# Cross-attention and feed-forward block on one core: first scores moved into the projection rounds, convolution bias moved to ScalarE

### Which function is being tuned?

```python
# attention: keys and values come from ctx, queries from layernorm(x)
q, k, v = split_heads(ln(x) @ Wq + bq), split_heads(ctx @ Wk + bk), split_heads(ctx @ Wv + bv)
_, idx = top_k(norm(q, axis=-1), L // 2)          # 64 of 128 tokens of each head
q, k, v = (take_along_axis(a, idx[..., None], 2) for a in (q, k, v))
context = softmax(q @ k.T / sqrt(8)) @ v
full = zeros(...).at[..., idx, :].set(context)    # tokens that were not chosen stay zero
x = x + merge_heads(full) @ Wo + bo
# feed-forward: both linear layers quantise tokens to 8 bits and weights to -1, 0, 1
h = bit_linear(ln(x), w1)
h = silu(depthwise_conv1d(h, conv_w) + conv_b)    # 3 taps along the tokens
x = x + bit_linear(h, w2)
```

### What was edited?

- The 16 s-units of group 0 and their maxima are placed in the last three projection rounds (4, 6 and 6 units); their maxima are turned at the end of rounds 6 and 7, and moved by DMA ahead of the loads of the last two groups' operands. Stage 2 then begins with the s-units of group 1 beside the t-units of group 0. PSUM banks are dealt out anew for this.
- The fourth set's token choice goes beside the units of that first step of stage 2, as do the masks for the queries and the scales of the weights.
- In a projection round VectorE takes the moments of the next group, the values and the next group's normalised tokens first, and the token choice after them; GpSimd clears a group's operands once that group's tokens are normalised.
- The value bias has a load and a semaphore of its own on SyncE's queue; before, it was the last load of ScalarE's queue, and both ScalarE and VectorE waited for all of that queue's loads.
- The convolution's bias: ScalarE copies it into a bank (`seed`) after each SiLU, and the taps add to it. The bf16 product of each convolution and its preparation on GpSimd go. Four products ahead of stage 3 write the banks once, and four seeds follow.

The core of the diff:

```diff
...
+    FIRST = {5: (0, 4), 6: (4, 10), 7: (10, 16)}
...
+        psX, psC, psQ, psK, psV = bank[0:5]
+        psN = bank[5][:, 0:128]
+        psW = bank[4][:, 0:2]
+        nmbank = bank[5][:, :].bitcast(BF16)[:, 768:1024]
+        pvbank, natbank, tbank, mbank, sbank = bank[0], bank[1], bank[2:4], bank[4], bank[6:8]
...
+            sp.dma_start(bv_r[:, :, :], bv.partition_broadcast(128).unsqueeze(1).broadcast_to([128, G, D]))\
+                .then_inc(S["bv_in"], 16)
...
-                if g == 5:
-                    ones_rows(0, 4)
+                if g == 3:
+                    ones_rows(0, 2)
+                if g == NG - 1:
+                    move_max(sp, 0)
...
             store_parts(NG - 1)
+            move_max(sp, 1)
+
             load_products(NG - 2)
-            ones_rows(4, 3)
-            for p in range(2):
-                move_max(sp, p)
-
+            ones_rows(2, 5)
...
                 inv_std(S["var_ok"], S["rstd_ok"], g + 1)
+
+                pool.wait_ge(S["xn_ok"], g + 1)
                 clear(g)
...
-            act.dma_start(bv_r[:, :, :], bv.partition_broadcast(128).unsqueeze(1).broadcast_to([128, G, D]))\
-                .then_inc(S["b_in"], 16)
...
+                if g == NG - 2:
+                    maxima(0)
             low(NG - 1)
+            maxima(1)
             projections_over(act)
...
-            attend(0, None)
...
+            def seed(f, b):
+
+                act.activation(ybank[b][:, :], bias_all[:, :], ACT.Copy).then_inc(S["seed_ok"], 1)
+
+            def silu_seed(f, u, b):
+                silu(f, u, b)
+                act.wait_ge(S["z_ok"], G * f + b + 1)
+                seed(f + 1, b)
...
+            for b in range(G):
+                act.wait_ge(S["flags_ok"], b + 1)
+                if b == 0:
+                    act.wait_ge(S["cw_in"], 32)
+                seed(0, b)
...
+            tokens(1)
+            dve.wait_ge(S["bv_in"], 16)
             for g in range(1, NG):
-                tokens(g)
+                if g + 1 < NG:
+                    moments(g + 1)
                 values(g - 1)
                 if g + 1 < NG:
-                    moments(g + 1)
+                    tokens(g + 1)
+                if g % 2 == 0:
+                    select_begin((g - 2) // 2)
+
+                for n in range(*FIRST.get(g, (0, 0))):
+                    maximum(0, n)
+                    if n == 7:
+                        split(0)
                 if g % 2 == 0:
                     m = (g - 2) // 2
-                    select_begin(m)
                     for i in range(3):
...
+            select_begin(NSETS - 1)
+            split(1)
...
             m = NSETS - 1
-            last_set = {0: lambda: select_begin(m), 9: lambda: select_end(m)}
+
+            def weight_scales():
+                dve.wait_ge(S["wabs_ps"], 1)
+                chain(dve.tensor_scalar(wabs[:, :], psW, 1.0 / (HID * D), SMALLEST, ALU.mult, ALU.max))
+                chain(dve.reciprocal(wsc[:, :], wabs[:, :]))
+                chain(dve.reciprocal(winv[:, :], wsc[:, :]))
+
+            beside = {2: lambda: query_masks(0, NSETS - 1), 12: lambda: weight_scales(), 15: lambda: select_end(m)}
             for i in range(ROUNDS):
-                last_set[1 + i] = lambda i=i: select_round(m, i)
-
-            def query_masks():
-                dve.wait_ge(S["m_ps"], NSETS)
-                dve.tensor_copy(mask_all[:, :].rearrange("p (g b h) -> p g b h", g=NG, b=G),
-                                psW[:, :].rearrange("p (g h b) -> p g b h", g=NG, b=G)).then_inc(S["mask_ok"], 1)
-            last_set[13] = query_masks
-
-            dve.memset(pvbank[:, :], 0.0).then_inc(S["pv_clear"], 1)
-            attend(0, None, last_set)
-            projections_over(dve)
-            dve.wait_ge(S["mask_ok"], 1)
-            for s in range(1, NG):
+                beside[4 + i] = lambda i=i: select_round(m, i)
+            attend(1, 0, beside)
+            attend(2, 1)
+            attend(3, 2, {3: lambda: query_masks(NSETS - 1, NSETS)})
+            for s in range(4, NG):
...
+            def first_scores(n0, n1):
+
+                if n0 == 0:
+                    pe.wait_ge(prod_in[0], PROD)
+                    pe.wait_ge(mask_in[0], 32)
+                    pe.wait_ge(ones_in[0], 16)
+                for n in range(n0, n1):
+                    for last in s_unit(0, n):
+                        pass
+                    last.then_inc(S["s_done"], 1)
...
+                    squares(g - 1)
...
+                if g in FIRST:
+                    first_scores(FIRST[g][0], FIRST[g][0] + 2)
                 if g == 0:
                     pe.wait_ge(S["const_b"], 2)
                 pe.wait_ge(S["sq_ok"], g + 1)
                 less(psQ, qkp[g][:, 1, 0, :], (S["qhi_ok"], g + 1), S["q_less1"])
                 less(psK, qkp[g][:, 0, 0, :], (S["khi_ok"], g + 1), S["k_less1"])
-                if g == 6:
-                    pe.wait_ge(S["w_step"], 2)
-                    pe.matmul(psW[:, 0:2], ones[:, :], wabs[:, :], start=True, stop=True).then_inc(S["wabs_ps"], 1)
+                if g in FIRST:
+                    first_scores(FIRST[g][0] + 2, FIRST[g][1])
+                if g == NG - 2:
+                    pe.wait_ge(S["top_step"], SEL * (NSETS - 2) + 1)
+                    turn_max(0)
...
             less_middle(NG - 1)
             squares(NG - 1)
-
-
-            def s_unit(s, n):
-                b, half, q4 = n // 4, n % 2, n % 4 // 2
-                N = UNITS * s + n
-                if N >= SRING:
-                    pe.wait_ge(S["max_ok"], N - SRING + 1)
-                else:
-                    pe.wait_ge(S["cT_sb" if N else "xT_sb"], NG)
-                rows, c = slice(64 * half, 64 * half + 64), slice(b * T, (b + 1) * T)
-                for i in range(4):
-                    k = 2 * i + q4
-                    yield pe.matmul(sbank[N % SRING][:, i * T:(i + 1) * T], qop[s][rows, k, c], kop[s][rows, k, c],
-                                    start=True, stop=True)
+            pe.wait_ge(S["top_step"], SEL * (NSETS - 1) + 1)
+            turn_max(1)
...
-                if not (isinstance(f, int) and f < 1):
-                    pe.wait_ge(S["z_ok"], G * (f - 1) + b + 1)
-                pe.matmul(ybank[b][:, :], ones_b[:, :], bias_rows[:, :], start=True, stop=False)
+
+                pe.wait_ge(S["seed_ok"], G * f + b + 1)
                 for tap in range(TAPS):
                     last = pe.matmul(ybank[b][:, :], xqT[u][:, b, tap:tap + T], w1t[:, tap, :],
-                                     start=False, stop=(tap == TAPS - 1))
+                                     start=False, stop=(tap == TAPS - 1), skip_group_check=True)
                 last.then_inc(S["y_ps"], 1)
...
+            for b in range(G):
+                pe.matmul(ybank[b][:, :], ident_b[:, :], w2t[:, :, :].rearrange("p c k -> p (c k)"), start=True, stop=True)\
+                    .then_inc(S["flags_ok"], 1)
...
```

More of the change, by code:

```diff
@@ L44, in xattn_ffn_kernel @@
     CHUNKS = 4
-    UNUSED = 96
+    UNUSED = 96 + 320
+    FIRST = {5: (0, 4), 6: (4, 10), 7: (10, 16)}
     ctx_g = ctx_in.rearrange("(g b) t d -> g t b d", b=G)
@@ L83, in xattn_ffn_kernel @@
         nmb = [sb(f"nmb{i}", [128, 2, 2, H], BF16) for i in range(2)]
+        nmT = [sb(f"nmT{i}", [2 * H, 2 * T], BF16) for i in range(2)]
         stats = sb("stats", [128, G, 6], F32)
@@ L131, in xattn_ffn_kernel @@
         parked = op_most[:, NG - 2, :, :, :].rearrange("p f k t -> p (f k) t")
+        wq_sb, wk_sb = [parked[:, 12 + i, :].bitcast(F32)[:, 0:D] for i in range(2)]
         qkp = [parked[:, 6 * (g - 2):6 * (g - 1), :].rearrange("p (f a) t -> p f a t", f=2) if g in (2, 3)
@@ L137, in xattn_ffn_kernel @@
         ctx = whole
-        bias_left = sb("bias_left", [TAPS, HID], F32)
-        bias_part = [sb(f"bias_part{i}", [TAPS, HID], BF16) for i in range(3)]
         wtmp = sb("wtmp", [128, 512], F32)
@@ L321, in clear @@
                     if g == NG - 2:
+                        pool.wait_ge(S["wp_ok"], 4)
                         for early in (2, 3):
@@ L363, in _ @@
             mask_rows(NSETS - 2)
-            xbo(0)
+            for g in range(3):
+                xbo(g)
             mask_rows(NSETS - 1)
-            for g in range(1, NG):
+            for g in range(3, NG):
                 xbo(g)
@@ L389, in _ @@
                         .then_inc(S["wtap_ok"], 1)
[L392 to L414, removed]
             for g in range(3):
@@ L439, in low, with maxima @@
                 act.activation(qkp[g][:, 0, 2, :], psK[:, :], ACT.Identity, bias=bk_c[:, 0:1]).then_inc(S["klo_ok"], 1)
+            def maxima(p):
+                act.wait_ge(S["nm_ps"], p + 1)
+                if p >= 2:
+                    wait_moved(act, p - 2)
+                act.activation(nmT[p % 2][:, :], nmbank[0:2 * H, 0:2 * T], ACT.Copy).then_inc(S["nm_ok"], 1)
             def stage1(g):
@@ L451, in stage1 @@
                 else:
```

(128 more changed lines are left out.)

63 lines of the change are left out of this document (19 added, 44 removed).

### What does the profiler show before the change?

The page is one execution under the profiler, slowest core; times in us unless marked ns, Lnnn a source line. Parts: engine busy times, 40 slices in busy tenths (PEclk is TensorE's granted clock), DMA queues, the critical chain, the costliest instruction groups (busy, mean ns, idle before and its releaser), DMA issues.

```text
span 352.3 us, 8336 instructions
## 1 busy us (share of the span) xinstructions
PE 291.3 (83%) x3018; PEld 174.0 (49%) x3030; DVE 257.6 (73%) x806; ACT 198.9 (56%) x375; POOL 95.7 (27%) x144
## 2 busy tenths in 40 slices
PE   0886867575629798999999999689999999999953
PEld 0464544353315455566656666444555555455432
DVE  7345858646897789999999996646977977973642
ACT  1375756352017576888788788422655545546542
POOL 7555855540380599700000001110100101100000
PEclk9989898988557899999999999969999999999995
DMA  7458999999503400000000000000010110010001
GB/s 184 76 140 234 268 266 257 289 331 365 198 0 85 104 4 5 7 5 6 5 6 7 4 4 5 3 0 2 0 30 1 32 30 0 30 30 4 30 30 30
DMA packets 25537, 27.32 MB, mean 78 GB/s; under 512 B 2953, under 2 KB 23817, under 8 KB 23948
## 3 DMA queue, kind: packets, MB, share of 16 engines
q1 hardware_dynamic: 24172, 26.43, 26.1%
q10 hardware_dynamic: 816, 0.26, 1.0%
q0 software_dynamic: 512, 0.13, 0.2%
HBM read 17.90 MB, written 8.39 MB: 75 GB/s over the span
## 4 chain that ended last, share of the span: by engine, by line
PE 56%; DVE 14%; SPq 10%; DMA 7%; ACT 6%; issue 5%; ACTq 1%; DVEq 0%
PE bank L1136 24%; PE bank L983 7%; PE bank L1012 7%; DVE negmax L690 5%; PE bank L901 5%; SPq L258 5%; DMA scr<-qkp 4%; DMA bv_r<-in_L_xattn_bv_dram 3%; PE bank L1050 2%; PE bank L1156 2%; PE bank L1146 2%; DVE nmb L698 2%; DVE ctxn L717 2%; PE bank L1134 1%; SPq L218 1%
## 5 line engine op out<-in xcount | busy, mean ns | idle before, releaser
L690 DVE TENSOR_REDUCE negmax<-bank 128x4 f32<-128x512 f32 x128 | 83.8, 684 | 15.1 <-PE bank L983 15.0
L476 ACT ACTIVATE probs<-bank 128x512 f32<-128x512 f32 x128 | 73.7, 596 | 36.6 <-PE bank L999 36.6
L1136 PE MATMUL bank<-w1t,xqT 128*128 128x512 f32 x192 | 89.7, 604 | 1.5 <-ACT xqT L525 1.1
L347 POOL TENSOR_TENSOR rstd<-vare,minus_half 128x4 f32<-128x4 f32 x16 | 16.8, 1048 | 167.8 <-DVE vare L593 167.8
L1136 PEld LDWEIGHTS bank<-w1t,xqT 128*128 128x128 f32 x192 | 37.3, 194 | 34.0 <-issue 33.0
L983 PE MATMUL bank<-op_most 64*128 64x128 bf16 x448 | 45.4, 234 | 9.4 <-DVE negmax L690 8.3
L1012 PE MATMUL bank<-probs,v_all 128*18 128x128 f32 x1024 | 45.0, 284 | 2.6 <-ACT probs L476 1.3
L999 PE MATMUL bank<-op_most 64*128 64x128 bf16 x448 | 43.3, 226 | 2.2 <-DMA op_most<-nmT 2.2
L983 PEld LDWEIGHTS bank<-op_most 64*128 64x128 bf16 x448 | 26.9, 100 | 28.9 <-DVE negmax L690 18.1
L530 ACT ACTIVATE z<-bank 128x512 f32<-128x512 f32 x32 | 18.9, 591 | 29.3 <-PE bank L1136 29.3
L536 ACT ACTIVATE z<-z,zsc 128x512 f32<-128x512 f32 x32 | 21.2, 712 | 20.9 <-DVE zsc L800 20.9
(11 more groups left out here) (135 smaller groups left out, 477.4 us busy)
## 6 DMA issues: line engine op xcount, KB each, us to landing
op_most<-scr SPq DMA_DIRECT2D x42, 256.0 KB, 7.0
scr<-qkp SPq DMA_DIRECT2D x6, 768.0 KB, 8.9
ctx_sb<-in_ctx_dram SPq DMA_DIRECT2D x8, 256.0 KB, 6.8
out_dram<-osb SPq DMA_DIRECT2D x8, 256.0 KB, 2.3
x_all<-in_x_dram SPq DMA_DIRECT2D x3, 512.0 KB, 6.6
scr<-op_most SPq DMA_DIRECT2D x2, 768.0 KB, 9.1
op_last<-scr SPq DMA_DIRECT2D x6, 256.0 KB, 5.5
op_most<-nmT SPq DMA_DIRECT2D x56, 4.0 KB
```

Source lines behind the costliest of these rows:

```text
L476: act.activation(probs[N % PRING][:, :], tbank[n % TRING][:, :], ACT.Exp, scale=SCALE).then_inc(S["exp_ok"], 1)
L690: dve.tensor_reduce(negmax[N // 8 % 2][:, b % 2, h0:h0 + 7:2], sbank[N % SRING][:, :].rearrange("p (h k) -> p h k", h=4), AX.X, ALU.max, n ...
L1136: last = pe.matmul(ybank[b][:, :], xqT[u][:, b, tap:tap + T], w1t[:, tap, :], start=False, stop=(tap == TAPS - 1))
```

### How fast was the old version?

| | |
|---|---|
| Time, median of 3 runs | 353.82 us (353.02 to 353.9) |
| The profiled execution's own time | 354.12 us |
| Its span | 352.3 us |
| Mean granted clock of TensorE | 0.918 of full speed |
| Busy: PE, DVE, ACT, POOL | 291.3, 257.6, 198.9, 95.7 us |
| Row maxima of a unit (L690, DVE), x128 | 684 ns each |
| SiLU of one 128x512 bank (L530, ACT), x32 | 591 ns each |
| Bytes read from and written to HBM | 17.90 and 8.39 MB |

### What was predicted before the run?

Three places were taken to bound the kernel, among them the value bias load at the start and DMA in the later rounds. 353.8 - 14 - 4.5 = 335.3 us, said as 336, range 328 to 346.

### Did it help?

The edit saved 4.6% of the run time.

The changed kernel takes 337.04 us (median of 4 runs, 336.09 to 339.46) where the kernel before took 353.72: a ratio of 0.9543, 95% interval 0.9491 to 0.9594. The profiled execution took 336.09 us, with a span of 334.3 us where before had 352.3. The experiments ran on two chips, beside the kernel before, which took 351.3 us on the first and 353.5 on the second; these two are medians of its fast executions, a few slow ones being left out.

A forecast was written before the change was run, and what follows sets the result against it.

The forecast's parts named there:

- the middle of the kernel: First step of stage 2, ending near 109 us where it ended at 126.5: minus 17 us, of which 14 kept.
- stage 3: Convolutions: 32 bias products at 0.22 us make 7.0 us, less 2.5 us of products and seeds ahead: minus 4.5 us.
- The start: Stage 1: ScalarE idles 4.40 us until the value bias lands at 15.4 us; loading it apart gives 3 us back.
- Longer rounds: Later projection rounds: sixteen maxima of 0.68 us on VectorE lengthen them by 4 us; stage 1 still ends near 82 us.
- The first step of stage 2: Can start only when the last store of parts, issued at 81.6 us, has landed: 89 us, an estimate.
- The end of that step: First step of stage 2: 89 + 14.2 + 6 us, the 6 for the token choice, so it ends near 109 us.
- What the end was compared with: Kernel before: the first step of stage 2 was taken to end at 126.5 us, where the steady pace is reached.
- The four products and four seeds ahead of stage 3: Ahead of stage 3: they cost 2.5 us, counted against the gain there.
- The way to the slower side: Rounds 5 to 7: VectorE and TensorE block each other, 11 us of maxima lengthen stage 1: 356 us; chance of slower 0.04.

### Why the forecast time was right, and which of its terms were not

The forecast was 336 us, from 14 us less in the middle of the kernel and 4.5 less in stage 3. Measured were 337.04 us, a ratio of 0.9543. The total held, but one cause was missing from it, a point of the trace was misread, and part of the agreement is luck. In the two profiles the middle gave back 11.8 us and not 14, and stage 3 gave back 6.2 and not 4.5, of which only 3.6 belong to the change. The two errors point opposite ways. With 11.8 and 3.6 us the sum would have been 338.4 us.

**The main cause of the outcome.** It is no single one. The largest piece alone is that GpSimd's residual additions no longer run beside the split of a pair of maxima, the operation on VectorE that takes the high part of the maxima before they are moved. In the trace of before that split stood 5.55 us on VectorE instead of 0.18, on the path; holding the additions back in the kernel before, and changing nothing else, brought 346.82 us where before took 351.3 (ratio 0.9826, interval 0.9719 to 0.9933). The bias by ScalarE alone had a ratio of 0.994 (0.989 to 0.9989), the new order of the projection rounds alone 0.9972, which its interval (0.9923 to 1.0022) doesn't tell from none. The product of the three is 0.974, and all three together measured 0.9726. Run beside each other on one chip, the kernel before took 353.5 us, that kernel with all three and without the move of the first group's scores 343.57, and the changed kernel 338.82. So 9.9 of 14.7 us can be had without moving the scores, and the move adds 4.75.

The change itself holds no addition back. With the new order alone the split still stood 5.57 us, and with the bias by ScalarE alone 5.56, so as far as the runs tell it is the move of the scores that parts the split from the additions in the changed kernel, and the move is then worth that piece and the 4.75 us together. No run had the new order and the bias by ScalarE together with the additions left free. In the changed kernel no collision with a split was seen: the second pair's is done at 86.2 us, ahead of GpSimd's additions at 88.0, and the next at 96.2 us finds three additions already finished.

**The start, forecast as 3 us back.** It held: ScalarE's first copy of a query product came at 12.35 instead of 15.41 us. Up to the seventh round the lead stayed (64.78 against 67.78 us), although ScalarE then idled 8.70 us for a store. It need not last: in a kernel with the same order and the scores left alone, that copy came at 67.57 us.

**Longer rounds, forecast as 4 us, so that the rounds end as before near 82 us.** The end held: the last store of parts was issued at 82.59 instead of 81.61 us. That the scores cost the rounds 4 us is not shown. With the new order and the scores left alone the store was issued at 79.01 us in one kernel and at 81.55 in another, so they cost between 1.0 and 3.6 us.

**The first step of stage 2, forecast to wait until 89 us for that store.** The time was 2.4 us too late, and another wait ended last. In the profiled run of the changed kernel TensorE waited 3.09 us for VectorE, whose rounds of token choice stood ahead of the copy that starts the fourth set, and the first units of the step ran at 86.6 us; no engine waited for the store there. The forecast's wait stands close behind: with the third pair's maxima moved ahead of the last group's loads, which changes nothing up to this point, the store landed at 89.64 us and held ScalarE for 1.45 us.

**The end of that step, forecast at 109 us with the token choice beside it.** It ended at 108.3 us, so its length was well judged (21.7 us from 86.6). The last 1.64 us were a wait for the moved maxima. With these moved ahead of the last group's loads the wait went, and 4.88 us of a mask product beside GpSimd's additions came in its place: 340.84 us, beside 338.82 for the changed kernel.

**What the end was compared with.** Here lies the error. The forecast took 126.5 us, where the steady pace was first read, for the end of the first step in the kernel before. The second step starts at 120.18 us there; 126.5 lies within it. The difference is 11.85 us and not the 17 that was worked out. Keeping 14 of the 17 for waits that could not be seen hid most of this. The unseen wait was in fact in the kernel before: its first step was as long as the new one, 98.4 to 120.2 us, with no token choice in it, because of the standing cast and the late maxima. The row that says so, a cast at 5.55 us in a kernel where casts of that size take 0.18, was in the chain, and the forecast has no term for it.

**Stage 3, forecast as 4.5 us less.** With the bias by ScalarE as the only change, the time from the last row maximum to the end fell from 144.3 to 140.7 us: 3.6 us, with the first convolution at about half clock in both (0.56 and 0.59 on average). The term was over-sized, since a group gave back 0.69 us instead of 0.88: without the bias product six products of a convolution take 2.79 us instead of 2.74, so 0.17 us is gained for each and not 0.22. Eight groups make 5.5 us and not 7.0. The four products and four seeds ahead of stage 3 cost 1.9 us and not 2.5: the first convolution comes 26.0 us after the last row maximum instead of 24.1. The profiled run of the changed kernel shows 6.2 us. The additional 2.5 us are not the change's: in another execution of the same program the first convolution took 5.47 us at a clock of 0.51 instead of 2.84 at 1.00, and the span was 337.6 instead of 334.3 us. In four of the five profiles with the seeds it ran at 0.51 to 0.59.

**The way to the slower side.** The forecast named VectorE and TensorE blocking each other through rounds 5 to 7 for 11 us. The last store came 1.0 us later than before, and at most 3.6 us later than with the same order and the scores left alone, so most of the 11 us of maxima did not lengthen the rounds. ScalarE carried 2.4 us of seeds in a group of 12.7 us without making TensorE wait.

**Left open.** What the new order of the rounds is worth between 0 and 2.7 us; and how much of the 4.75 us of the scores' move would remain if the additions also kept clear of the second step's mask product, which was not tried. In the profiles that product stood 0.88 us in the changed kernel and 0.67 in the one without the move, instead of 0.18, so it is a matter of 0.5 to 0.7 us in each.

### What carries over to other kernels?

The cast that took 5.55 us in one place and 0.18 us in the median was a wait in disguise, since with the additions held back it took 0.18 us there too: sort a line's durations by size before costing a step, and look at what GpSimd does in the same stretch. Before comparing an end with an end, find the same instruction in both schedules (here the first product of the second step), as a row that shows the steady pace may lie a step further on. Work that GpSimd may do at any time is worth keeping clear of the operations that the trace shows standing beside it: with the additions tied to points behind the splits the kernel before took 346.82 us instead of 351.3. Untied, they met another operation when the schedule shifted: in before they held a cast for 5.55 us, and with the moved maxima first a mask product for 4.88.

### What did the runs show of the hardware?

In these traces GpSimd's residual additions held VectorE up, and the hold lasted to the end of a run of them. A cast of 32 elements a lane from SBUF to SBUF stood 5.55 us (0.18 in the median), a maximum of two SBUF inputs 5.56 (0.19), a product of two SBUF inputs 4.88 (0.18 in the median). Each began while a run of GpSimd additions (8.57, 8.57 and 6.16 us, about 1.2 us each) was on, and ended within 0.1 us of its end. So it stood for several additions, not only for the one under way. Row maxima, which read PSUM, ran beside such runs in 0.68 to 0.69 us each, as elsewhere (684 ns in the mean), and in the changed kernel an addition on VectorE with one input in PSUM and one in SBUF took 0.42 us in the midst of a run of 6.17 us, as elsewhere (415 ns in the median).

The granted clock of TensorE fell from 1.0 to 0.50 of full speed ahead of stage 3 in all nine profiles, after stretches in which TensorE was busy 0.5 to 1.3 of 2 us. For one and the same program it was back at 1.0 by 222 us in one execution and only after 226 us in another, which moved the first convolution from 2.84 to 5.47 us. Differences of 2 to 3 us at this place, like the 2.6 us between these two, should not be given to a change on one profile.
